# Two-layer recurrent and mixture-of-experts model: single blocks spread among the expert tiles, routing steps reordered, GpSimd given half of a normalisation

## The diff under test

There are four parts.

1. Singles: instead of the last nine tiles, tile 7 and every 4th behind it in layer 0 (every 8th in layer 1) is a single. The last tile stays a single. The tables of tiles are written in the new places, the singles' part by tile 3. All expert loops are unrolled.
2. Layer 0's routing: `choose` and `count` of a pair move to the odd bodies, `slots` of a pair to the even body before the one that had it, behind `divide`; the totals and the last `slots` come one body earlier, `begins` and `tiles` two and one.
3. SyncE issues the weights of the first four tiles before it waits for the sent rows, then all four row loads, all ahead of the barrier.
4. In the merge, GpSimd writes the normed rows of the last four tiles of each pair, ScalarE those of the first four.

```diff
+FIRST_SINGLE, PERIOD = 7, (4, 8)
+RANKED = {3: 0, **{2 * p + 2: p for p in range(1, PAIRS - 1)}}
+def single(la, t):
+    n = t - FIRST_SINGLE
+    return n // PERIOD[la] if n >= 0 and n % PERIOD[la] == 0 else None
+
 def blocks(la, t):
-    return 1 if isinstance(t, int) and t >= WHOLE[la] else HALVES
+    return HALVES if single(la, t) is None else 1
...
-        def tile_rounds(eng, la, first, end, body):
-            start, stop = first, WHOLE[la] - 2
-            while start < WB + 1 or (stop - start) % WB:
-                body(start, start % WB, start // WB)
-                start += 1
-            rounds(eng, start, stop - start, body, WB)
-            for t in range(stop, end):
+        def each_tile(first, end, body):
+            for t in range(first, end):
                 body(t, t % WB, t // WB)
...
-                if g >= LEAD - 1 and g % 2 == 1:
-                    last = ranks((g - LEAD + 1) // 2, bank)
+                if g in RANKED:
+                    last = ranks(RANKED[g], bank)
...
-                if g == G - 3:
+                if g == G - 4:
                     totals()
...
             def apply(i):
                 act.wait_ge(s.rs_made, i + 1)
-                for j in range(PT):
+                for j in range(GT):
                     last = nc.scalar.activation(XN[:, i * PT + j, :], X[:, i * PT + j, :], ACT.Identity,
                                                 scale=M_SM[i % 4][:, 7, j:j + 1], bias=M_SM[i % 4][:, 8, j:j + 1])
...
                 mask(g)
                 if g + 1 < G:
                     phi(g + 1, (g + 1) % 2)
-                if g % 2 == 0:
-                    if g < G - 2:
-                        slots(g // 2)
-                else:
-                    if g < G - 3:
-                        count((g + 1) // 2)
-                    if g == G - 3:
-                        slots(PAIRS - 1)
-                if g == G - 1:
+                if g == 0:
+                    slots(0)
+                    choose(1)
+                    count(1)
+                if g == G - 4:
+                    slots(PAIRS - 1)
+                divide(g)
+                if g % 2 == 0 and g // 2 + 1 < PAIRS - 1:
+                    slots(g // 2 + 1)
+                if g % 2 == 1 and g // 2 + 2 < PAIRS:
+                    choose(g // 2 + 2)
+                    count(g // 2 + 2)
+                if g == G - 3:
                     begins()
-                divide(g)
-                if g == G - 1:
+                if g == G - 2:
                     tiles()
-                if g % 2 == 0 and g // 2 + 1 < PAIRS:
-                    choose(g // 2 + 1)
-                    if g == G - 4:
-                        count(PAIRS - 1)
...
+        def pool_merge(pool):
+            s = LNS
+            for i in range(PAIRS):
+                pool.wait_ge(s.rs_made, i + 1)
+                for j in range(GT, PT):
+                    last = pool.tensor_scalar(XN[:, i * PT + j, :], X[:, i * PT + j, :], M_SM[i % 4][:, 7, j:j + 1],
+                                              M_SM[i % 4][:, 8, j:j + 1], ALU.mult, ALU.add)
+                last.then_inc(s.xp_made, 1)
...
             arrive(sp)
+            for t in range(WB):
+                first_weights(sp, 0, t)
             for s in (D0.sent0, D0.sent1):
                 sp.wait_ge(s, 16 * GT * G // 2)
-            load_rows(sp, 0, 0, 0)
-            first_weights(sp, 0, 0)
-            load_rows(sp, 0, 1, 1)
+            for t in range(WB):
+                load_rows(sp, 0, t, t)
             sp.wait_ge(phase_done, ENGINES)
-            first_weights(sp, 0, 1)
-            for t in range(2, WB):
-                load_rows(sp, 0, t, t)
-                first_weights(sp, 0, t)
             sp_experts(sp, 0)
```

More of the change, by code:

```diff
@@ L95, in all, with of_singles, of_whole @@
         return self.base + self.n
+def single(la, t):
+    n = t - FIRST_SINGLE
+    return n // PERIOD[la] if n >= 0 and n % PERIOD[la] == 0 else None
 def blocks(la, t):
-    return 1 if isinstance(t, int) and t >= WHOLE[la] else HALVES
+    return HALVES if single(la, t) is None else 1
 def stored(la, t):
     return 16 * sum(blocks(la, u) for u in range(t % 2, t + 1, 2))
[L108 to L112, removed]
+def of_singles(table, la):
+    n = PERIOD[la]
+    first = FIRST_SINGLE + 1 - n
+    return table[:, first:first + n * SINGLES].rearrange("p (a b) -> p a b", b=n)[:, :, n - 1]
+def of_whole(table, numbers, la):
+    n = PERIOD[la]
+    first = FIRST_SINGLE + 1 - n
+    pieces = [(table[:, 0:first], numbers[:, 0:first])] if first else []
+    return pieces + [(table[:, first:first + n * SINGLES].rearrange("p (a b) -> p a b", b=n)[:, :, 0:n - 1],
+                      numbers[:, first:first + (n - 1) * SINGLES].rearrange("p (a b) -> p a b", b=n - 1))]
 def program(nc, a, out):
@@ L226, in some @@
             return namedtuple("Sems", names)(*(sem(f"{n}_{layer}") for n in names))
-        LNS = some(1, "ln_steps var_made sd_made rs_made xn_made xn_turned xt_made logits_made lg_kept")
+        LNS = some(1, "ln_steps var_made sd_made rs_made xn_made xp_made xn_turned xt_made logits_made lg_kept")
         N0 = some("n0", "ln_steps var_made sd_made rs_made xn_made logits_made lg_kept rt_steps onehot_made "
@@ L308, in program @@
         H_EXPERT = th(2 * E + 1)
+        H_TE = th(SINGLES)
         H_PAST = th(SINGLES, 2 * E + 1)
@@ L413, in load_rows @@
             n = blocks(la, t)
-            at = sp.value_load(TR[0:1, bass.ds(t, 1)], min_val=0, max_val=disp[la].shape[0] // P - n)
+            at = sp.value_load(TR[0:1, t:t + 1], min_val=0, max_val=disp[la].shape[0] // P - n)
             sp.dma_start(F_D[q][:, 0:n, :], disp[la].rearrange("(t p) d -> p t d", p=P)
@@ L421, in load @@
             def load(t, q, use):
-                if isinstance(t, int) and t == WHOLE[la]:
+                if t == FIRST_SINGLE:
                     hold(sp, singles_made, la + 1)
-                e = sp.value_load(TE[0:1, bass.ds(t, 1)], min_val=0, max_val=E - 1)
+                e = sp.value_load(TE[0:1, t:t + 1], min_val=0, max_val=E - 1)
                 if la == 0:
@@ L435, in load @@
                 load_result(sp, la, e, q)
-            tile_rounds(sp, la, WB, TILES[la], load)
+            each_tile(WB, TILES[la], load)
         def pool_store_y(pool, la):
@@ L447, in store @@
                         in_=F_Y[q % 2][:, h, :], in_offset=None).then_inc((f.y_out0, f.y_out1)[q % 2], 16)
-            tile_rounds(pool, la, 0, TILES[la], store)
+            each_tile(0, TILES[la], store)
         def all_stored(sp, la):
@@ L524, in turn @@
                 pe.wait_ge(s.xn_made, i + 1)
+                pe.wait_ge(s.xp_made, i + 1)
                 if i >= 2:
@@ L704, in result @@
                 pe.wait_ge(f.y_kept if la else E0.summed, t + 1)
-                if la and isinstance(t, int) and t == 1:
+                if la and t == 1:
                     pe.wait_ge(RW.s_kept, CREDIT + G)
@@ L729, in pe_experts @@
                 result(0, 0, 0)
-            tile_rounds(pe, la, 1 + la, n - 1, body)
+            each_tile(1 + la, n - 1, body)
             hidden(n - 1, (n - 1) % WB, (n - 1) // WB)
@@ L907, in keep_logits @@
                                             PS[:, bank, 0:GT * E].rearrange("p (t e) -> p t e", e=E), ACT.Copy)
-                if g >= LEAD - 1 and g % 2 == 1:
-                    p = (g - LEAD + 1) // 2
+                if g in RANKED:
+                    p = RANKED[g]
                     last = nc.scalar.activation(D_EQ[:, p * PT:(p + 1) * PT, :],
@@ L1019, in act_experts @@
                 last_keep()
-                tile_rounds(act, la, 2, TILES[la], lambda t, q, use: hidden(t, q))
+                each_tile(2, TILES[la], lambda t, q, use: hidden(t, q))
                 return
@@ L1025, in act_experts @@
             hidden(0, 0)
-            tile_rounds(act, la, 1, n - 2, both)
+            each_tile(1, n - 2, both)
             for t in (n - 2, n - 1):
@@ L1252, in slots @@
                 if p < PAIRS - 1:
-                    v.wait_ge(s.lg_kept, 2 * p + LEAD)
+                    v.wait_ge(s.lg_kept, 2 * p + 3 if p else LEAD)
                 else:
@@ L1283, in tiles @@
                 step(v.tensor_scalar(tef, tef, float(E - 1), None, ALU.min))
-                v.tensor_copy(TE[:, 0:n], tef)
+                for table, numbers in of_whole(TE, tef, 0):
+                    v.tensor_copy(table, numbers)
                 step(v.tensor_tensor(D_TT, D_TT, CNT[:, 3, :].unsqueeze(1).to_broadcast([P, n, E]), ALU.mult))
@@ L1288, in tiles @@
                 step(v.scalar_tensor_tensor(out=tef, in0=ITILE[:, 0:n], scalar=2.0, in1=tef, op0=ALU.mult, op1=ALU.add))
-                v.tensor_copy(TR[:, 0:n], tef).then_inc(counts_made, 1)
+                for table, numbers in of_whole(TR, tef, 0):
+                    last = v.tensor_copy(table, numbers)
+                last.then_inc(counts_made, 1)
```

(53 more changed lines are left out.)

## The computation

```python
def reference(...):                     # x: 32 x 256 x 128, float32, so 8192 tokens
    xn = _layernorm(x)
    s = _L0_attn_ref(xn, Wq, Wk, Wv, Wo)          # linear attention, 16 heads
    g = _silu(_L0_ffn_ref(xn, ...))               # 8 experts, each token goes to the best one
    x = x + s * g
    xn = _layernorm(x)
    s = _L1_attn_ref(xn, ...)                     # recurrence with decay, 16 heads
    g = _silu(_L1_ffn_ref(xn, ...))               # 8 experts, each token goes to the best two
    return x + s * g

def _moe_forward(x, ...):                         # layer 0
    logits = x @ centroids.T
    assign = jnp.argmax(logits, axis=-1)
    onehot = jax.nn.one_hot(assign, E)
    disp = jnp.einsum('te,td->etd', onehot, x)
    xn = (disp - mu) * jax.lax.rsqrt(var + LN_EPS) * ln_g[:, None, :] + ln_b[:, None, :]
    h = jax.nn.relu(jnp.einsum('etd,edf->etf', xn, W1) + b1[:, None, :])    # 128 -> 512
    y = disp + jnp.einsum('etf,efd->etd', h, W2) + b2[:, None, :]           # 512 -> 128
    return jnp.einsum('te,etd->td', onehot, y)
```

## Where the time went without the edit

| | |
|---|---|
| median of 3 runs | 993.28 us (989.78 to 993.78) |
| profiled execution | 997.4 us, span 995.1 us |
| mean granted TensorE clock (1 is full) | 0.916 |
| busy: PE, DVE, ACT, POOL | 85%, 68%, 49%, 52% of the span |
| stages, from the trace: attention of layer 0; its experts; merge; recurrence; experts of layer 1; combination | to 160; 172 to 314; 318 to 380; to 675; to 951; to 995 us |

### Its profile

The page is one execution under the profiler, slowest core; times in us unless marked ns, Lnnn a source line. Parts: engine busy times, 40 slices in busy tenths (PEclk is TensorE's granted clock), DMA queues, the critical chain, the costliest instruction groups (busy, mean ns, idle before and its releaser), DMA issues.

```text
span 995.1 us, 20613 instructions
## 1 busy us (share of the span) xinstructions
PE 850.0 (85%) x5482; PEld 770.1 (77%) x5482; DVE 677.8 (68%) x1859; ACT 486.8 (49%) x1117; POOL 513.1 (52%) x503
## 2 busy tenths in 40 slices
PE   5998995999995497879999999998999999999700
PEld 4778884899984496768888888887899999999700
DVE  7677784655553978898999999995444444444456
ACT  6477642767764572124444444434344443434356
POOL 2336462455552001477888888771455454545435
PEclk9899997999998556889999999998999999999965
DMA  6931015677775201011111111044677777777678
GB/s 176 387 129 42 25 57 147 190 202 215 211 205 165 109 1 42 22 46 43 50 44 54 43 56 45 30 125 126 193 209 208 212 206 207 210 210 195 193 229 285
DMA packets 152225, 137.97 MB, mean 139 GB/s; under 512 B 14254, under 2 KB 124812, under 8 KB 150892
## 3 DMA queue, kind: packets, MB, share of 16 engines
q1 hardware_dynamic: 139436, 111.05, 38.7%
q0 software_dynamic: 12736, 26.31, 7.7%
HBM read 90.92 MB, written 42.19 MB: 134 GB/s over the span
## 4 chain that ended last, share of the span: by engine, by line
PE 52%; DVE 19%; issue 10%; DMA 7%; ACT 6%; POOL 3%; SPq 2%; DVEq 1%; POOLq 1%; ACTq 0%; PEldq 0%
PE PS L697 15%; PE PS L709 15%; PE PS L759 5%; PE PS L780 4%; DVE ARENA L1765 3%; DMA ybuf<-ARENA,DST 3%; DMA ARENA<-ybuf 2%; PE PS L598 2%; POOL disp L499 2%; DVE XN L1806 2%; PE PS L781 2%; ACT XN_ROWS L864 2%; PE PS L687 2%; DVE B L1781 2%; PE PS L537 1%
## 5 line engine op out<-in xcount | busy, mean ns | idle before, releaser
L445 POOL DMA_INDIRECT ybuf<-ARENA,DST x206 | 197.8, 960 | 238.8 <-DVE ARENA L1681 126.7
L1001 ACT ACTIVATE ARENA<-PS,ARENA 128x256 f32<-128x256 f32 (+1 forms) x448 | 167.6, 456 | 167.5 <-PE PS L697 135.0
L697 PE MATMUL PS<-ARENA,XN 128*128 128x256 f32 (+1 forms) x896 | 204.3, 372 | 12.8 <-issue 7.4
L709 PEld LDWEIGHTS PS<-XN,ARENA 128*128 128x128 f32 x1648 | 200.8, 193 | 5.7 <-ACT ARENA L1001 1.1
L709 PE MATMUL PS<-XN,ARENA 128*128 128x128 f32 x1648 | 203.2, 276 | 0.7 <-ACT ARENA L1001 0.7
L697 PEld LDWEIGHTS PS<-ARENA,XN 128*128 128x128 f32 x896 | 156.2, 194 | 34.6 <-issue 13.4
L780 PE MATMUL PS<-XN,TOEP 128*128 128x256 f32 x512 | 153.6, 382 | 1.5 <-POOL XN L2027 1.5
L2036 POOL DMA_INDIRECT disp<-XN_ROWS,POS x128 | 128.5, 1004 | 38.4 <-issue 38.4
L2027 POOL TENSOR_TENSOR XN<-ARENA 128x1024 f32<-128x1024 f32 x48 | 92.2, 1949 | 94.7 <-ACT ARENA L1075 94.1
L781 PEld LDWEIGHTS PS<-XN,TOEP 128*128 128x128 f32 x512 | 97.6, 191 | 13.0
L499 POOL DMA_INDIRECT disp<-XN_ROWS,POS x64 | 63.6, 993 | 82.3 <-DVE POS L1264 60.7
(11 more groups left out here) (277 smaller groups left out, 1382.6 us busy)
## 6 DMA issues: line engine op xcount, KB each, us to landing
XN<-in_L_ffn_w SPq DMA_DIRECT2D x144, 256.0 KB
XN<-in_L_ffn_W SPq DMA_DIRECT2D x80, 256.0 KB
ARENA<-disp SPq DMA_DIRECT2D x94, 130.0 KB, 2.3
disp<-XN SPq DMA_DIRECT2D x10, 1040.0 KB, 15.9
ARENA<-ybuf SPq DMA_DIRECT2D x32, 256.0 KB, 4.5
X<-in_L_attn_x SPq DMA_DIRECT2D x16, 256.0 KB, 4.5
ARENA<-ybuf SPq DMA_DIRECT2D x8, 512.0 KB, 5.3
ARENA<-XN_ROWS SPq DMA_DIRECT2D x16, 256.0 KB, 2.6
```

The costliest lines, as they stand in the source:

```text
L445: pool.indirect_dma_start(out=ybuf, out_offset=bass.IndirectOffsetOnAxis(ap=DST[:, q, h:h + 1], axis=0), in_=F_Y[q % 2][:, h, :], in_offse ...
L697: last = pe.matmul(PS[:, 2 + 2 * par + c // 2, (c % 2) * SLOT:(c % 2) * SLOT + n], F_W1[q][:, c * P:(c + 1) * P], F_X[par][:, 0:n], start= ...
L709: last = pe.matmul(PS[:, 6 + par, h * D:(h + 1) * D], F_H[par][:, c, h * P:(h + 1) * P], F_W2[q][:, c, :], start=(c == 0), stop=(c == FC - 1))
L1001: last = nc.scalar.activation(F_H[par][:, c, 0:n], PS[:, 2 + 2 * par + c // 2, (c % 2) * SLOT:(c % 2) * SLOT + n], func, bias=F_PAR[par][: ...
```

## Measured

The edit cost 2.4% of the run time.

The changed kernel takes 1016.25 us (median of 4 runs, 1014.95 to 1018.11) against 993.11 us before: a ratio of 1.024, 95% interval 1.021 to 1.027. It is slower by 2.4%, where 968 us had been forecast.

What follows compares the result with a forecast made beforehand. The prediction took separate limits: GpSimd's sends, attention's end and loads at the handover, SyncE and loads in the singles, VectorE and TensorE in the merge. 11 - 2 + 11 + 4 = 24 us off 993.3 gave about 968 us, range 957 to 981.

Steps and rivals of the forecast that it cites:

- the forecast took 5.5 us off each expert stage: Expert stages of both layers: spreading the singles takes 5.5 us from each, 11 in all; unrolled loops count as nothing.
- a single costs only its matmuls: Expert loops: among whole tiles, which TensorE bounds, a single adds only its matmul time; 5.5 us off each layer.
- The reading of the tail: Stretches of singles: TensorE idles 4.75 us in layer 0, 5.74 in layer 1, while SyncE and loads feed it tile by tile.
- the forecast took 11 us off and added 2: Layer 0's attention to experts: earlier positions take 11 us off, less 2 us for choice and count before the first divide.
- The positions of pair 6: Layer 0's routing: ready at 137 us before; one body (about 8 us) earlier, sends end near 149, drain near 155.
- The 2 us taken for choice and count: Layer 0's handover: 2 us deducted from the gain because choice and count now stand before the first divide.
- the first rows would be in SBUF by the barrier: Start of layer 0's experts: attention's end and the loads hold it at about 158 us, first rows then already in SBUF.
- The forecast's floor of 158 us: Layer 0's handover: attention's own end and the loads hold the start at about 158 us; 11 us taken off.
- the row it counted from: Layer 0's handover in the old profile: the steady expert matmuls begin only at 172.5 us.
- forecast 4 us off: Merge: halving ScalarE's part moves the cadence from 5.63 to about 5.25 us, plus half a group of rows: 4 us.
- the one named first: Merge limit: VectorE, busy 33.1 of 36 us, named before TensorE, 28.0 at half clock; cadence only to about 5.25 us.
- The way to the slower side: Attention, merge and experts: VectorE's order, GpSimd's writes, unrolled code and denser loads cost 16 + 4 + 22 us; slower 0.03.

## Review

### Why the prediction was wrong

**The main cause.** The kernel became 2.4% slower because the single tiles, put among whole tiles, exposed a second limit of the expert loop (the two expert stages took 14.1 us more), and because the reordered routing delayed layer 0's attention and with it the start of the experts (10.9 us later, 6.7 of them by the order). The limit is a loop through the indirect stores. The result of a tile must be added, passed through ScalarE (in layer 0), stored by GpSimd, and have landed before VectorE may write the destinations of the fourth tile behind it. Only after that does VectorE make that tile's input and add the next result. From the sum to the release one pass took 6.5 us in the median in layer 0 (5.8 to 8.2), and the next sum comes 0.6 us later. Meanwhile TensorE has the work of two tiles. Two whole tiles are 7.5 us of matmuls (3.73 us each in the chain of waits), a little more than the usual pass; a whole one and a single are only about 5.6. So TensorE waited nine times in layer 0 once the singles began, 1.0 to 2.0 us each, and with two earlier waits 13.6 us in all, where the old kernel had 3.0 of the same waits and 3.1 more that its profile puts down to VectorE. With eight destination buffers and four result buffers, and all else as changed, the changed kernel went from 1.024 to 0.991 of the time before, and these waits went from 13.6 to 1.6 us.

**The singles: the forecast took 5.5 us off each expert stage; 9.4 and 4.7 us came on.** The step that failed was that among whole tiles, which TensorE bounds, a single costs only its matmuls. Outside the last 36.5 us of layer 0's stage, TensorE was idle for 1.9 us in the old kernel and for 11.4 in the changed one, and with the deeper buffers again for 1.7. The row that warned of it stood in the old trace: 10.7 us of VectorE's waits before the destinations ended with a store, and 7.3 of them stood before 287 us, where the stretch of singles began. The reading of the tail, that SyncE and the loads feed it, was the smaller error. With the singles last, the deeper buffers took TensorE's idle time in the last 36.5 us of layer 0's experts from 10.3 to 8.0 us (8.5 in the old kernel), so the stores held a part of it; then ScalarE waited 7.7 us there for rows and TensorE 3.0 us for ScalarE, and 3.8 us stood behind the last matmul. But 5.5 us a layer was too much for it. With the deeper buffers and the singles spread, 5.7 us of idle time stayed in layer 0's last 36.5 us and 5.2 in layer 1's, where the old kernel had 8.5 and 9.3.

Spreading, measured by undoing it, cost 1.2 points with the shallow buffers (1.024 against 1.012, intervals 1.021 to 1.027 and 1.005 to 1.019) and 0.6 where the order was put back as well (1.012 against 1.006, intervals that overlap). With the deep buffers it gained 0.6.

**The handover: the forecast took 11 us off and added 2; it came out 10.9 us later.** Two steps failed. The positions of pair 6 were assumed to come one body (8 us) earlier because their call stands earlier in VectorE's list; but the bodies themselves became later. Choice and positions now asked for logits and ranks that ScalarE had only just been given, VectorE waited 14.6 us for ScalarE at them, and the choice, count and statistics stood ahead of the masks, for which TensorE waited 10.5 us (0.7 with the old order). The positions of pair 6 came at 137.3 us, as before, those of the last pair at 149.9 instead of 144.5, and GpSimd's last send was issued at 159.9 us instead of 157.6. The 2 us taken for choice and count were the term for this, and the last matmul of attention's output projection began 15.9 us later than before (173.6 against 157.7). The second step was that the first rows would be in SBUF by the barrier: they were issued behind eight weight loads that waited for the tables, and landed at 176.8 us. With the old order of routing put back alone, the kernel took 1.012 instead of 1.024 of the time before, and the experts began 6.7 us earlier.

The 11 us had no sum behind them either. The forecast's floor of 158 us stood 10 us before the first hidden matmul of the old kernel (168.0) and 14.5 before the row it counted from (172.5). And its terms, 24 us off 993.3, give 969.3 us where 968 was stated.

**The clock at the start of the experts explains little.** TensorE was busy for 7.7 of 12.9 us between 166 and 178.9 us, at a granted clock of 0.54, and the first eight instructions of a hidden layer behind it took 3.75 us, against 1.97 later, at 0.50: the lower of its levels, 1.2 GHz. By 187 us it had 1.00. The Trainium skill, "TensorE: Matmul & The Clock Gate", section "What's actually happening", says that the throttled state is the default and activity releases it; the trace agrees. But the old kernel's first eight took the same 3.75 us at 0.50, behind 8.2 us of idle time. Only the second eight differ, 2.3 us against 1.7 in the chains.

**The merge: forecast 4 us off, measured 4.1 off merge and recurrence together, of which 3.2 in the merge.** The pairs now follow each other at 5.2 to 5.3 us, as the chain of the changed kernel shows, against 5.63 before (start us, us, what; PE is TensorE):

```profile
361.82 1.91 PE PS L541 x8
363.74 3.21 PE PS L550 x16
367.10 1.94 PE PS L541 x8
369.04 3.21 PE PS L550 x16
372.41 1.94 PE PS L541 x8
```

The size was right. The engine was not the one named first: transposes (1.9 us) and logits (3.2 us) of TensorE at half clock fill the interval.

**The way to the slower side** had been named with a stall of 1 us in every attention body, GpSimd's writes slowing VectorE in the merge, and 0.2 us a tile in the experts, and 1011 us. The first is what happened in kind; of the second nothing shows; the third has the order of size (13.6 us over 40 tiles in layer 0 is 0.34 us each) but put it to denser loads and unrolled code, where the stores held the loop. That the 1011 us came within about 5 us of the measured time is therefore partly luck. The 0.03 for it was too little.

**What stays open.** With the singles and the order both put back, the kernel was still 0.6 points (0.3 to 0.8) slower than before, though the merge gave about 3 us back. In that profile the start of the experts was 4.0 us late, which fits the order of the first loads, and layer 1's experts took 3.0 us more, with 37.7 us of VectorE's waits for stores against 25.1. Whether the unrolled loops make that was not tried by itself: each run kept them. Nor were the spread singles with the deeper buffers run with the old routing. Putting the first rows ahead of the weights moved the first matmul in the profile, but not the measured time beyond its interval.

### What to carry to other kernels

Where a buffer is reused after a store, add up the loop from result to landed store to the work that waits for it, and compare it with the work of the bottleneck engine between the two. A loop of about 7 us beside 7.5 us of work looks like a loop bound by TensorE, and any shorter tile exposes it. When a step is moved earlier in an in-order engine's list, look at what it reads and at what it now stands ahead of: a step that reads what another engine makes in the same body turns the whole engine into a waiter, and whatever follows it in the list comes later. Before a short piece of work is moved out of a tail into the steady part, look there for waits of the engine that feeds the bottleneck, and not only of the bottleneck.

### What the runs showed of the hardware

The indirect stores of 64 KB (128 rows of 512 bytes) released a waiting VectorE 2.9 to 5.3 us after the start of their issue, 3.6 us in the median of the 20 waits in the changed kernel's layer 0, where 176 GB/s were moved; in the kernel before it was 2.4 to 4.7 us, 3.5 in the median, at 197 GB/s. With the deeper buffers no instruction of VectorE in the experts waited for a store any more, and layer 1's experts moved 207 GB/s instead of 195.

GpSimd's normed rows cost VectorE nothing that shows. They ran beside VectorE's statistics, and eight of these took 1.64 to 1.65 us in every pair, with the first pair's, which ran before GpSimd's first row, at 1.64. The additions to X took 1225 ns in the mean against 1193 before, but none of them ran beside GpSimd's rows, and the first, 6.5 us ahead of GpSimd's first row, took as long as the others. The Trainium skill, "SBUF — State Buffer", section "Terms", describes a port pair that VectorE and GpSimd take exclusively for whole instructions; no block by it shows here, and whether the additions would meet one no run shows.
